# Context keys and values made for all batches in front of the pipeline and kept in DRAM; both 1024-row weights held in SBUF

**Profile.** How to read it: one execution, slowest core, us unless ns; L and a number is a source line. 1 busy time by engine, 2 the same in 40 slices (tenths; PEclk the granted TensorE clock), 3 DMA queues, 4 the chain that set the end, 5 groups by cost and what they waited for, 6 DMA issues and landing times.

```text
span 5146.4 us, 148723 instructions
## 1 busy us (share of the span) xinstructions
PE 5001.8 (97%) x49240; PEld 4112.6 (80%) x49240; DVE 3025.0 (59%) x7921; ACT 4157.7 (81%) x17043; POOL 700.0 (14%) x1227
## 2 busy tenths in 40 slices
PE   8999999999999999999999999999999999999997
PEld 6888888888888888888888888888888887888875
DVE  4565565565555655655665666556556656655553
ACT  5888888888888888888888888888888888888874
POOL 0111111111111111111111111111111111111111
PEclk8999999999999999999999999999999999999997
DMA  3211211212212112112112121121121121211211
GB/s 112 78 62 57 79 62 57 79 45 74 76 45 77 62 57 79 62 57 79 51 69 79 43 77 63 56 79 62 57 79 58 61 79 44 76 68 53 77 59 38
DMA packets 101414, 337.76 MB, mean 66 GB/s; under 512 B 8720, under 2 KB 66896, under 8 KB 68048
## 3 DMA queue, kind: packets, MB, share of 16 engines
q0 software_dynamic: 36576, 266.35, 14.1%
q1 hardware_dynamic: 64496, 68.39, 4.1%
HBM read 313.74 MB, written 20.97 MB: 65 GB/s over the span
## 4 chain that ended last, share of the span: by engine, by line
PE 50%; ACT 30%; DVE 9%; issue 8%; DVEq 1%; ACTq 0%; POOL 0%; POOLq 0%
ACT ps L751 24%; PE ps L1158 7%; PE ps L1160 5%; PE ps L1159 5%; PE ps L1252 4%; PE ps L1295 4%; DVE negmax L979 4%; PE ps L1361 4%; PE ps L1333 3%; PE ps L1322 3%; PE ps L1344 3%; PE ps L1310 2%; PE ps L1328 2%; PE ps L1166 2%; PE ps L1276 1%
## 5 line engine op out<-in xcount | busy, mean ns | idle before, releaser
L751 ACT ACTIVATE ps<-ps,negmax 128x77 f32<-128x77 f32 (+2 forms) x6144 | 2064.3, 368 | 292.9 <-DVE negmax L979 290.8
L751 ACT ACTIVATION_READ_ACCUMULATOR ps<-ps,negmax 128x1 f32 x6144 | 1462.9, 245 | 0.7
L979 DVE TENSOR_REDUCE negmax<-ps 128x4 f32<-128x308 f32 (+2 forms) x1792 | 924.1, 563 | 207.5 <-PE ps L1262 92.5
L681 POOL TENSOR_TENSOR small<-small 128x1 f32<-128x1 f32 (+1 forms) x448 | 259.5, 579 | 2507.9 <-DVE small L956 2289.3
L1158 PE MATMUL ps<-tail_h,coTh 128*128 128x256 f32 x2048 | 593.3, 290 | 3.9 <-DVE coTl L1085 3.4
L974 DVE TENSOR_TENSOR zTl<-ps,zTh 128x256 fp32r<-128x256 f32 x512 | 211.0, 422 | 626.1 <-ACT zTh L731 625.9
L1159 PE MATMUL ps<-tail_l,coTh 128*128 128x256 f32 x2048 | 575.5, 281 | 0.0
L1160 PE MATMUL ps<-tail_h,coTl 128*128 128x256 f32 x2048 | 574.0, 280 | 0.0
L823 ACT ACTIVATE probs<-ps 128x512 f32<-128x512 f32 x768 | 399.6, 618 | 126.8 <-PE ps L1333 126.8
L1158 PEld LDWEIGHTS ps<-tail_h,coTh 128*128 128x128 f32 x2048 | 386.6, 189 | 43.6 <-issue 35.6
L1159 PEld LDWEIGHTS ps<-tail_l,coTh 128*128 128x128 f32 x2048 | 387.1, 189 | 0.0
(11 more groups left out here) (206 smaller groups left out, 12274.4 us busy)
## 6 DMA issues: line engine op xcount, KB each, us to landing
tail_h<-parted_f POOLq DMA_DIRECT2D x64, 1024.0 KB, 5.1
tail_l<-parted_f POOLq DMA_DIRECT2D x64, 1024.0 KB, 7.0
tail_h<-parted_wo POOLq DMA_DIRECT2D x63, 1024.0 KB, 5.2
tail_l<-parted_wo POOLq DMA_DIRECT2D x63, 1024.0 KB, 7.1
xin<-x_dram SPq DMA_DIRECT2D x64, 256.0 KB, 3.4
x<-x_dram SPq DMA_DIRECT2D x64, 256.0 KB, 2.7
out<-xr SPq DMA_DIRECT2D x64, 256.0 KB, 2.2
cin<-ctx_dram SPq DMA_DIRECT2D x64, 77.0 KB
```

Of the source, the lines that this page charges most:

```text
L681: nc.gpsimd.tensor_tensor(rstd[:, stage, ts], veps[:, stage, ts], minus_half[:, ts], ALU.pow).then_inc(rstd_ready[stage], 1)
L751: ins = nc.scalar.activation(scores, scores, ACT.Exp, bias=negmax[w][:, t, h:h + 1], accum_out=sums[w][:, t, h:h + 1])
L979: nc.vector.tensor_reduce(dst, bank(s)[:, 0:heads * width].rearrange("p (h k) -> p h k", h=heads), AX_X, ALU.max, negate=True).then_inc(ma ...
```

**Timings so far.**

| | us |
|---|---|
| median of 3 runs (5138.77 to 5144.85) | 5144.47 |
| span of the profiled execution | 5146.4 |
| TensorE (PE) busy | 5001.8 (97%) |
| ScalarE (ACT) busy | 4157.7 (81%) |
| VectorE (DVE) busy | 3025.0 (59%) |
| GpSimd (POOL) busy | 700.0 (14%) |
| the chain that ended last: PE, ACT, DVE, issue | 50%, 30%, 9%, 8% |
| DMA moved 337.76 MB; the GpSimd queue 266.35 MB of it | 14.1% of 16 engines' span |

**Computes.**

```python
# block 0
q = split_heads(rms(x) * norm_w @ wq)          # 256 -> 1024 columns
k, v = split_heads(c @ wk), split_heads(c @ wv)    # 256 -> 1024 columns, from the context alone
x = x + softmax(q @ k.T) @ v @ wo                  # wo has 1024 rows
# block 1
x = x + mha(ln1(x), ln1(x), causal=True) @ m_proj_w + m_proj_b
x = x + mha(ln2(x), c, causal=False) @ c_proj_w + c_proj_b   # ck_w, cv_w applied to c: 256 -> 256
x = x + relu(ln3(x) @ f_w1 + f_b1) @ f_w2 + f_b2   # f_w2 has 1024 rows
```

**Change tried.** Keys and values of the context no longer belong to the loop. In front of the pipeline, 8 groups of 8 batches (616 context rows each) are transposed (`ct`), multiplied by the four weights (`ka` in halves of 308 rows and pieces of 128 columns, `va` in windows of 128 rows), copied out of PSUM by ScalarE and VectorE into small rings, and stored to four DRAM tensors. Keys are now made by `three` split products too. In the pipeline, the sync queue fetches each batch's keys and values when the last reader of the batch before is done. The SBUF of the early stage is used again for the pipeline's tiles, among them the two weights with 1024 rows, which are loaded and split once.

```diff
 LOOP_ORDER_TEXT
-rms+ pv.1.1:6 v0.0-:2 proj.1.0:6 ...
+rms+ pv.1.1:6 proj.1.0:6 ...
-v0.1-:4 pv0.1-:3 ...
+pv0.1-:3 ...
-sk2.0:5170 sk2.1:6432 k1-:5 q1.1-:1 pv.2.0:2 pv.2.1:7 ck-:3 qsB.1-:6501 cv-:2 proj.2.1:3 ...
+sk2.0:5170 sk2.1:6432 k1-:5 q1.1-:1 pv.2.0:2 pv.2.1:7 qsB.1-:6501 proj.2.1:3 ...
-ctx+:2 qsB.0-:0347 v1-:1 norm.3.0 k0.0+:5 turn.3.0:6 stat.3.1 k0.1+:2 norm.3.1 turn.3.1:1 ...
+qsB.0-:0347 v1-:1 norm.3.0 turn.3.0:6 stat.3.1 norm.3.1 turn.3.1:1 ...
 HEAD_ORDER_TEXT
+ct.0.0@0:0 ct.0.1@0:1 ct.0.2@0:2 ka.0.0.0@0:3 ka.0.0.1@0:4 ... va.7.4.2@0:7
...
+            kring = early_sb("kring", [P, KRING, HALF])          # KRING, KCRING, VRING, VCRING = 4, 2, 3, 2
+            vring = early_sb("vring", [P, VRING, 512])
...
 sync
+            def load_batch(name, b):
+                ready = batch_in[name]
+                if name == "k0":
+                    for e in range(2):
+                        es = slice(D0 * e, D0 * e + D0)
+                        sp.dma_start(k0bd[es, :, e, :], batch_at(keys_b[:, es], b, "a p m s -> (a p) m s")).then_inc(ready, 16)
...
+                    if u["closes"] and more:
+                        s, v, _ = u["bank"][-1]
+                        sp.wait_ge(full[s], v)
+                        sp.sem_inc(batch_read[u["closes"]], 1)
+                        load_batch(u["closes"], b + 1)
...
+                    if m < M0:
+                        sp.dma_start(keys_of[m, :, at], kring[:, k % KRING, :]).then_inc(stored["k0"][k % KRING], 16)
...
 gpsimd
-            def load_parts(kind):
-                n = "wo0" if kind == "wo" else "f2"
-                nc.gpsimd.dma_start(tail_h[:], parted[n][0]).then_inc(tail_in[kind], 16)
-                nc.gpsimd.dma_start(tail_l[:], parted[n][1]).then_inc(tail_in[kind], 16)
 tensor
+                    elif n == "ka":
+                        s, at = take_bank(u), slice(hf * HALF, hf * HALF + HALF)
                         for k in range(KT):
+                            ins = three(bank(s)[:, 0:HALF], wh[name][:, k, ms], wl[name][:, k, ms], th[:, k, at], tl[:, k, at],
+                                        k == 0, k == KT - 1)
+                        ins.then_inc(full[s], 1)
+                    elif n == "va":
...
                         for k in range(KT):
+                            ins = three(bank(s)[0:t, 0:cols.stop - cols.start], th[:, k, at], tl[:, k, at],
+                                        wh[name][:, k, cols], wl[name][:, k, cols], k == 0, k == KT - 1)
                         ins.then_inc(full[s], 1)
-                                ins = pe.matmul(bank(s)[:, j * S:(j + 1) * S], wt[:, k, m * P:(m + 1) * P],
-                                                cT[:, k, :], start=(k == 0), stop=(k == KT - 1))
```

More of the change, by code:

```diff
@@ L16 @@
 EPS_LN = 1e-5
+GROUP, GROUPS, WINDOWS, HALF = 8, 8, 5, 308
+KRING, KCRING, VRING, VCRING = 4, 2, 3, 2
 MASKED = -1e30
@@ L79 @@
 HEAD_ORDER_TEXT = """
[L80 to L84, removed]
+ct.0.0@0:0 ct.0.1@0:1 ct.0.2@0:2 ka.0.0.0@0:3 ka.0.0.1@0:4 ka.0.0.2@0:5 ka.0.0.3@0:6 ka.0.0.4@0:7 ka.0.0.5@0:0
@@ new lines @@
+ka.7.0.1@0:6 ka.7.0.2@0:7 ka.7.0.3@0:0 ka.7.0.4@0:1 ka.7.0.5@0:2 ka.7.0.6@0:3 ka.7.0.7@0:4 ka.7.0.8@0:5 ka.7.0.9@0:6
+ka.7.1.0@0:7 ka.7.1.1@0:0 ka.7.1.2@0:1 ka.7.1.3@0:2 ka.7.1.4@0:3 ka.7.1.5@0:4 ka.7.1.6@0:5 ka.7.1.7@0:6 ka.7.1.8@0:7
+ka.7.1.9@0:0 va.7.0.0@0:1 va.7.0.1@0:2 va.7.0.2@0:3 va.7.1.0@0:4 va.7.1.1@0:5 va.7.1.2@0:6 va.7.2.0@0:7 va.7.2.1@0:0
+va.7.2.2@0:1 va.7.3.0@0:2 va.7.3.1@0:3 va.7.3.2@0:4 va.7.4.0@0:5 va.7.4.1@0:6 va.7.4.2@0:7
+turn.0@0:1 q0.2@0:4 q0.1@0:5 q0.3@0:6 qs0.0.1@0:7 qs0.1.1@0:0 q0.0@0:1 rms@1
@@ L85 @@
+qs0.0.0@0:5 qs0.1.0@0:6 tr0.1.1@0:1 tr0.0.1@0:0 qs0.0.3@0:2 tr0.1.0@0:4
+tr0.0.0@0:7 qs0.0.2@0:3 qs0.1.2@0:4 pv0.1@0:2 tr0.0.3@0:3 qs0.1.3@0:4 pv0.0@0:7
+tr0.1.2@0:3 tr0.0.2@0:6 tr0.1.3@0:3 pv0.2@0:4 pv0.3@0:6 wo.0@0:6
+stat.1.0@0 wo.1@0:4 stat.1.1@0 norm.1.0@0 norm.1.1@0 turn.1.1@0:0 turn.1.0@0:7 turn.0@1:5
 k1@0:3 q1.1@0:6 q0.1@1:4 qsB.0@0:1072 qsA@0:5364 q0.0@1:1 v1@0:0 qs0.0.1@1:7 q0.3@1:6 qs0.1.1@1:5 q0.2@1:2
@@ L89 @@
 HEAD_ACT_ORDER_TEXT = """
[L90 to L93, removed]
+ct.0.0@0 ct.0.1@0 ct.0.2@0 w.0@0 w.1@0 ka.0.0.0@0 ka.0.0.2@0 ka.0.0.4@0 ka.0.0.6@0 w.2@0 w.3@0 ka.0.1.0@0 ka.0.1.2@0
@@ L94 @@
+va.7.2.2@0 va.7.3.0@0 va.7.3.2@0 va.7.4.0@0 va.7.4.2@0
+turn.0@0 w.12@0 w.13@0 q0.2@0 q0.1@0 q0.3@0 q0.0@0 qs0.1.1@0 qs0.0.1@0
+tr0.1.1@0 qs0.1.0@0 tr0.0.1@0 qs0.0.0@0 qs0.0.3@0 tr0.1.0@0 qs0.0.2@0
+qs0.1.2@0 tr0.0.0@0 pv0.1@0 tr0.0.3@0 qs0.1.3@0 tr0.0.2@0 tr0.1.2@0 pv0.0@0 tr0.1.3@0 pv0.2@0
+pv0.3@0 turn.1.1@0 turn.1.0@0 turn.0@1 k1@0 q1.1@0 q0.1@1 qsB.0@0/0 qsB.0@0/1
 qsB.0@0/2 qsA@0/2 qsA@0/0 qsB.0@0/3 v1@0 qsA@0/3 qs0.0.1@1 q0.3@1 q0.0@1 q0.2@1 qsA@0/1 qsB.1@0/0 qsB.1@0/2
@@ L98 @@
 HEAD_DVE_ORDER_TEXT = """
[L99 to L102, removed]
+g.0@0 ct.0.0@0 ct.0.1@0 ct.0.2@0 w.0@0 w.1@0 ka.0.0.1@0 ka.0.0.3@0 ka.0.0.5@0 ka.0.0.7@0 ka.0.0.8@0 ka.0.0.9@0 w.2@0
@@ L103 @@
+ka.7.1.8@0 ka.7.1.9@0 va.7.0.1@0 va.7.1.1@0 va.7.2.1@0 va.7.3.1@0 va.7.4.1@0
+turn.0@0 w.12@0 w.13@0 rms@1 qs0.0.1@0/0 qs0.1.1@0/0 qs0.1.1@0/1 qs0.0.1@0/1
+qs0.1.0@0/0 qs0.0.0@0/0 qs0.0.3@0/0 qs0.1.0@0/1 qs0.0.0@0/1 qs0.0.3@0/1 qs0.0.2@0/0
+qs0.1.2@0/0 qs0.0.2@0/1 qs0.1.2@0/1 qs0.1.3@0/0 qs0.1.3@0/1
+pv0.3@0 pv0.2@0 pv0.1@0 pv0.0@0 norm.0@1 wo.0@0 stat.1.0@0 norm.1.0@0 wo.1@0 stat.1.1@0
 norm.1.1@0 turn.1.1@0 turn.1.0@0 turn.0@1 qsB.0@0/0 qsB.0@0/1 qsB.0@0/2 qsA@0/2 qsB.0@0/3 qsA@0/0 qsA@0/1 qsA@0/3
@@ L228, in sources @@
         return [("turn", 0)]
-    if n in ("k0", "v0", "ck", "cv"):
-        return [("ctx",)]
+    if n == "ka" and step[2:] == (0, 0):
+        return [("ct", step[1], j) for j in range(3)]
     if n == "qs0":
-        return [("q0", step[2]), ("k0", step[2] // 2)]
+        return [("q0", step[2])]
     if n == "tr0":
@@ L268, with opening_steps, closing_steps @@
 CARRIED = [(p, step) for step in LOOP_ORDER for p in sources(step) if (STAGES[p] + 1) % 3 < (STAGES[step] + 1) % 3]
+BATCH = {"k0": [("qs0", t, g) for t in range(2) for g in range(4)], "v0": [("pv0", i) for i in range(4)],
+         "kc": [("qs2", 0), ("qs2", 1), ("sk2", 0), ("sk2", 1)], "vc": [("pv", 2, 0), ("pv", 2, 1)]}
+def opening_steps(plan):
+    out = {}
+    for name, family in BATCH.items():
+        mine = [key for key in plan.pe if key[0] in family]
+        if plan is LOOP:
+            out[next(key for key in mine if key[1] == max(k[1] for k in mine))] = name
+        else:
+            out |= {next(key for key in mine if key[1] == tag): name for tag in {k[1] for k in mine}}
+    return out
+def closing_steps(plan):
+    out = {}
+    for name, family in BATCH.items():
+        mine = [key for key in plan.pe if key[0] in family]
+        if plan is LOOP:
+            out[[key for key in mine if key[1] == min(k[1] for k in mine)][-1]] = name
+        else:
+            for tag in {k[1] for k in mine}:
+                keys = [key for key in mine if key[1] == tag]
+                if plan is TAIL or len(keys) == len(family):
+                    out[keys[-1]] = name
+    return out
 def signals(plan):
@@ L323, in __init__ @@
         self.plan, self.batch, self.settle = plan, batch, settle
-        of = {key: {"place": k, **{r: [None] * n for r, n in USES[key[0][0]].items()}}
+        opens, closes = opening_steps(plan), closing_steps(plan)
+        of = {key: {"place": k, "opens": opens.get(key), "closes": closes.get(key), **{r: [None] * n for r, n in USES[key[0][0]].items()}}
               for k, key in enumerate(plan.steps)}
@@ L396, in decoder, with split_pair @@
         ps = stack.enter_context(nc.psum_tensor("ps", [P, 8, 512], F32))
-        split_names = ("wq0", "wv0", "mq", "mk", "mv", "mp", "cq", "cv", "cp", "f1")
+        early_names, late_names = ("wk0", "wv0", "ck", "cv"), ("wo0", "f2")
+        split_names = ("wq0", "mq", "mk", "mv", "mp", "cq", "cp", "f1")
         wh, wl = {}, {}
[L401 to L411, removed]
+        def split_pair(names, place):
+            for n in names:
+                rows, cols = w[n].shape
+                wh[n] = place("hi_" + n, [P, rows // P, cols], F32R)
+                wl[n] = place("lo_" + n, [P, rows // P, cols], F32R)
+        split_pair(split_names, sb)
+        keys_of = nc.dram_tensor("keys_of", [M0, P, NB * S], F32, kind="Internal").ap()
+        values_of = nc.dram_tensor("values_of", [NB * S, H * D0], F32, kind="Internal").ap()
+        cross_keys = nc.dram_tensor("cross_keys", [KT, 2, P, NB * S], F32, kind="Internal").ap()
+        cross_values = nc.dram_tensor("cross_values", [NB * S, H // 2 * 3 * D1], F32, kind="Internal").ap()
         ident = sb("ident", [P, P])
@@ L468, in decoder, with early_sb @@
         over = sb("over", [P, TT, H])
-        rows0 = sb("rows0", [P, 2, 4 * S])
         probs0 = sb("probs0", [P, 4, 512])
         probs1 = sb("probs1", [P, 8, 512])
+        with ExitStack() as early:
+            def early_sb(name, shape, dt=F32):
+                return early.enter_context(nc.sbuf_tensor(name, shape, dt))
```

(158 more changed lines are left out.)

332 lines of the change are left out of this document (194 added, 138 removed).

**Effect.** Change in run time: +4.9%.

The changed kernel takes 5392.28 us (median of 4 runs, 5390.15 to 5397.64) against 5143.91 us before. The ratio is 1.0488 with a 95% interval of [1.0472, 1.0503]: it is slower by 4.9%, where 0.7% faster was forecast.

The account below looks back on a forecast made before the run. The loop was taken as bound by dense TensorE products in some stretches and ScalarE's exponentials in one. Loop gain, front cost, and head and outside-batch savings gave 5144 - 296 + 299 - 40 = 5107 us, range 5000 to 5220.

Parts of the forecast that it names:

- The front: Ahead of the pipeline: added products and transposes, about 284 us dense on TensorE, plus 15 for fill, drain and ring waits.
- the three batches outside the loop: Batches not covered by the 61 loop turns: forecast to save 15 us.
- What leaves TensorE: In each loop turn: plain key products 5.25 us, value products 2.8 and 0.7; with the transposes 9 us.
- What of it binds: In the loop: only part of the 9 us is on the chain; a turn loses about 4.85 us, 61 turns 296.
- the cross keys: Key products on the loop's chain: their removal was counted as a full gain of 1.05 us per turn.
- half of the block 0 values: Value products on the loop's chain: their removal was counted as a full gain of 1.4 us per turn.
- ScalarE's copies: In the ScalarE stretch: copies of keys (107.0/64), values (26.7/64) and context (about 0.3) leave, together 2.4 us per turn.
- The reloads of the 1024-row weights: In the loop: they fill DMA that is mostly idle, so dropping them should bring nothing by itself.
- ScalarE's stretch: Loop part between 2521.6 and 2544.1 that ScalarE's exponentials were said to bind, ScalarE busy 20.1 of 22.5 us.
- The other side: Loop stretches held by softmax and normalisation latencies: a turn loses 3 us only, about 5220 us; chance of slower 0.31.

**Why the prediction was wrong.**

The main cause of the slowdown: making keys and values in front adds 288.3 us up to the first store, with TensorE dense, while the loop, from which this work was taken, gets shorter by only 46.7 us in 60 turns, because there most of the same work had stood in waits that ScalarE and VectorE set. With the fetches taken out of the loop its turns stayed as they were. With 8.9 us of idle products put back on TensorE where the context work had stood, a turn at a granted clock of 1.00 grew from 76.9 to 80.4 us, and 1.5 us of that came from a PSUM bank that was not free in time. With products in the waits ahead of one transposition alone, the kernel even got faster (5346.78 us). With ScalarE and VectorE relieved in one stretch, a turn lost 2.6 us.

- **The front.** Forecast: 299 us more, 25 back in the head and 15 saved by the three batches outside the loop, 259 us in all. Measured: 288.3 us more up to the first store and 2.3 more behind the sixtieth turn, 290.6, so 32 us of the miss of 285 are here. The front's last product ended 319.9 us after the start, where 299 were forecast for that stage, and the head behind it and the tail gave back 29 us, not 40. Leaving out five of the eight groups of batches ended the front 181.7 us earlier, 36.3 us per group, or 291 for eight; that this stage is bound by TensorE, with evictions and stores hidden, was forecast rightly. Per batch it takes 4.5 us, half of the 9 us that the same results took on TensorE in the loop, and it is slower all the same.
- **What leaves TensorE.** About 9 us per turn was forecast; waits of 7.3 us, where there had been 0.8, and a turn shorter by 0.5 to 1.6 us account for nearly all of it, so this term was right.
- **What of it binds: the step that failed.** The forecast took the full time of three pieces as a gain, 4.85 us per turn and 296 us in all: 1.05 us for the cross keys and 1.4 for half of the block 0 values, as they lay on the chain, and 2.4 for ScalarE's copies, as ScalarE was taken to set its stretch. Measured: 0.78 us per turn and 46.7 in 60 turns. The chain names the path that ended last, not how far behind the next one was. The step behind the cross keys started 0.2 us earlier, since it then waited for queries that ScalarE makes. Behind the values 1.4 us was gained and 1.2 lost again to the wait for a normalised tile. In ScalarE's stretch only 1.0 us of the copies lay on the chain, which ran there through VectorE's row maxima and normalisation too, and the second normalised tile came 0.4 us earlier: 1.4 us came off up to the hidden layer, where 1.05 + 2.4 were expected.
- **The lower clock.** No term of the sum had it. Two waits of 0.56 and 1.89 us, for normalised tiles ahead of the hidden layer, left TensorE busy for 0.8 of 2.7 us; in 46 of 60 turns the granted clock then fell from 1.00 to 0.50 and the turn was 1.1 us longer, about 50 us in all. With nine idle products in those waits every turn took 76.9 us and the kernel 5346.78 us. It explains a sixth of the miss, not more: without it the kernel is still 3.9% slower than before (1.0393, [1.0376, 1.0410]). The Trainium skill, "TensorE: Matmul & The Clock Gate", section "HAM oscillation — how this bites in real kernels", describes a loop that waits in every pass and starts each pass at the lower clock, and as the remedy an order of work in which the engine stays busy. This trace agrees in the 46 turns with a clock of 0.50 behind the waits, and work in those waits gave back 45 us; in the other 14 turns the clock stayed at 1.00 through the same waits.
- **The reloads of the 1024-row weights.** Dropping them was forecast to bring nothing by itself. No run dropped them alone; the traces agree in that no wait for them stood in a turn before and none for a fetch stands in it after.
- **The other side.** The prediction named the right mechanism as its rival, that the products merely fitted into softmax and normalisation latencies, but priced it at 3 us per turn. The turn lost 0.78 us, and so the 5220 us of this rival was also short of 5392.

The Trainium skill, "Perfetto Trace Analysis", section "Optimization Strategies", says that when the matmul engine waits, one should "optimize those engines that are blocking the critical path to keep the matmul engine going". The trace agrees: with half of the exponentials and all row maxima left out for one row tile of the causal attention a turn became 2.6 us shorter, although TensorE kept all its work, while 9 us less work on TensorE had given 0.78.

Two things stay open. All runs kept the order of steps as the change left it, the old one with the context steps cut out, so whether another order would turn the 7.3 us of waits into time was not tried. And no run shortened the waits ahead of the self-attention's output projection (1.6 us) and of the transposition for the cross attention (1.0 us): what they cost was read from the timelines.

**What to carry to other kernels.**

Work can be moved out of a loop at a profit only as far as it sets the loop's time: a dense chain piece is worth at most the distance to the next-latest operand, so look, for each step that is to go, at what its successor would wait for then and when that arrives. An engine that is 97% busy in a software pipeline with fixed orders may be full because its spare work was laid into the waits of others; work of that kind costs little there and its full time in a stage of its own. Products that only fill a wait need a PSUM bank that is free ahead of the wait, or they start behind it.

**What was not expected of the hardware.**

In 46 of 60 turns TensorE's granted clock fell to 0.50 after a stretch of 2.7 us with 0.8 us of work, in which no single wait was over 1.9 us; in the turn shown it was back at 1.00 within 6.5 us of the stretch's end. The same stretch passed in 14 of 60 turns with the clock at 1.00, so one turn does not show it. With the stretch filled to 2.4 of 2.7 us the clock stayed at 1.00 in the loop, and every turn had the same length.
